# A written timetable for the last 14 node tiles, and nine weight turns moved into the slice attention

**Profile.** One profiled execution on the slowest core, in us unless ns is written; L12 is line 12 of the kernel. 1 busy time (PEld: TensorE's weight loads), 2 busy tenths in 40 slices (PEclk: granted clock), 3 DMA queues, 4 the chain that ended last, 5 costly groups with the idle time before them and its releaser, 6 DMA issues.

```text
span 2604.6 us, 35525 instructions
## 1 busy us (share of the span) xinstructions
PE 2076.9 (80%) x8924; PEld 1541.7 (59%) x8924; DVE 1553.0 (60%) x3744; ACT 1581.6 (61%) x3866; POOL 1532.6 (59%) x1587
## 2 busy tenths in 40 slices
PE   1678569999999999987553668788788787788699
PEld 0566347777777776765442556566565565565368
DVE  7988976888778777776474234344444444445512
ACT  5431238888888888887553655566566655666410
POOL 0000057777777777777765777777777777774000
PEclk9899769999999999998876988899999888898789
DMA  8220034444444444444453444444444444443142
GB/s 204 69 89 10 30 88 119 124 128 125 126 125 124 125 124 123 127 117 120 132 162 100 121 132 128 129 129 135 129 126 134 128 131 129 125 125 96 48 99 74
DMA packets 145156, 300.23 MB, mean 115 GB/s; under 512 B 31588, under 2 KB 89618, under 8 KB 143087
## 3 DMA queue, kind: packets, MB, share of 16 engines
q0 software_dynamic: 75264, 205.62, 27.5%
q10 hardware_dynamic: 52000, 51.21, 6.5%
q1 hardware_dynamic: 17698, 41.13, 5.8%
HBM read 259.44 MB, written 38.40 MB: 114 GB/s over the span
## 4 chain that ended last, share of the span: by engine, by line
POOL 38%; PE 28%; issue 16%; DVE 14%; ACT 2%; DMA 2%; ACTq 0%; DVEq 0%; SPq 0%; POOLq 0%
POOL whole L713 38%; PE ps L1337 11%; PE ps L1554 3%; DVE arena_a L1631 3%; PE ps L1470 3%; DVE arena_a L1632 3%; PE ps L1475 2%; PE ps L1454 1%; PE ps L1126 1%; PE ps L1482 1%; DMA whole<-table,arena_a 1%; DVE whole L2157 1%; DVE head L2155 1%; DVE lnst L1660 1%; DVE arena_a L1586 1%
## 5 line engine op out<-in xcount | busy, mean ns | idle before, releaser
L713 POOL DMA_INDIRECT whole<-table,arena_a x1568 | 1525.6, 973 | 606.9 <-issue 475.8
L1337 PE MATMUL ps<-whole 128*125 x3968 | 1022.0, 410 | 258.7 <-SPq L617 117.0
L1337 PEld LDWEIGHTS ps<-whole 128*125 128x125 f32 x3968 | 785.1, 203 | 446.2 <-issue 319.8
L1965 DVE TENSOR_TENSOR whole<-ps,whole 125x257 f32 (+1 forms) x496 | 210.3, 424 | 770.4 <-PE ps L1337 741.9
L851 ACT ACTIVATE arena_b<-iota_row,arena_a 128x125 f32<-128x125 f32 (+1 forms) x1496 | 459.1, 387 | 78.6 <-issue 40.8
L853 ACT ACTIVATE whole<-arena_b,ones 128x1000 f32<-128x1000 f32 (+1 forms) x248 | 279.9, 1129 | 8.1
L842 ACT ACTIVATE arena_b<-iota_row,arena_a 128x125 bf16<-128x125 f32 x488 | 153.5, 388 | 33.0 <-issue 25.0
L2019 DVE RECIPROCAL whole<-whole 125x512 f32<-125x512 f32 x50 | 167.7, 3354 | 1.7
L1356 PE MATMUL ps<-arena_b,whole 128*125 128x384 f32 x400 | 156.3, 513 | 0.0
L702 POOL IOTA whole<- 1x992 f32 x1 | 0.9, 947 | 237.6 <-DVEq L1749 237.6
L1047 ACT ACTIVATE whole<-whole 125x512 f32<-125x512 f32 x50 | 31.6, 632 | 163.2 <-DVE whole L2157 163.1
(11 more groups left out here) (425 smaller groups left out, 2986.4 us busy)
## 6 DMA issues: line engine op xcount, KB each, us to landing
whole<-table,arena_a POOLq DMA_INDIRECT x1568
arena_a<-table ACTq DMA_DIRECT2D x100, 125.0 KB
whole<-xn_rows ACTq DMA_DIRECT2D x50, 125.0 KB
mix_rows<-whole ACTq DMA_DIRECT2D x50, 125.0 KB
table<-whole ACTq DMA_DIRECT2D x50, 125.0 KB
arena_b<-in_x_dram ACTq DMA_DIRECT2D x50, 125.0 KB
arena_b<-mix_rows ACTq DMA_DIRECT2D x50, 125.0 KB
x_rows<-whole ACTq DMA_DIRECT2D x50, 125.0 KB
```

Of the source, the lines that this page charges most:

```text
L713: pool.indirect_dma_start(gat[:, GRP * slot + k, 0:D], None, table[l], bass.IndirectOffsetOnAxis(ap=s_dst[:, n:n + 1], axis=0)).then_inc(s ...
L1337: mm = pe.matmul(ps[0:PT, banks[at % len(banks)], 0:width], onehot[:, ROUND * (r % 2) + QS * k + n, :], gat[:, bass.ds(slots[QS * k + n], ...
L1965: dve.tensor_tensor(to, ps[0:PT, banks[at % len(banks)], 0:width].unsqueeze(1), to, ALU.add).then_inc(s("agg_added"), 1)
```

**Old kernel.**

| what | before |
|---|---|
| median of 3 runs | 2613.08 us (2611.42 to 2616.46) |
| profiled execution | 2606.43 us, span 2604.6 us |
| PE busy | 2076.9 us (80%) |
| DVE busy | 1553.0 us (60%) |
| ACT busy | 1581.6 us (61%) |
| POOL busy | 1532.6 us (59%) |
| chain that ended last | POOL 38%, PE 28%, issue 16%, DVE 14% |

**Reference program.**

```python
xn = _layernorm(x)
x = x + _L0_gnn_ref(xn, edge_index, ...) + _L0_mix_ref(xn[None], ...)[0]
x = x + _L0_ffn_ref(_layernorm(x)[None], ...)[0]

def _gnn_layer(x, row, col, W, b, g, beta):          # run twice: layer 0, layer 1
    agg = segment_sum(x[col], row, n)
    h = (x + agg / deg) @ W.T + b
    hn = (h - mu) * rsqrt(var + EPS) * g + beta
    return silu(hn)

def _L0_ffn_ref(x, ...):                             # 8 heads, 64 slices, head size 64
    fx_mid, x_mid = x @ W_fx + b_fx, x @ W_x + b_x
    slice_weights = softmax((x_mid @ W_slice + b_slice) / temp)
    slice_token = einsum("bhnc,bhng->bhgc", fx_mid, slice_weights) / (slice_weights.sum(2) + 1e-5)
    attn = softmax(einsum(slice_token @ W_q, slice_token @ W_k) * SCALE)
    out_x = einsum("bhgc,bhng->bhnc", attn @ (slice_token @ W_v), slice_weights)
    return out_x.reshape(B, N, INNER) @ W_out + b_out
```

**Patch.** The greedy rule still places the steps of the first 36 tiles, with other groups for the statistics and an end of its even pace at tick 170 instead of 215. The steps of tiles 36 to 49 stand at ticks written down in a table, where a tile may pass several steps within a tick; within a tick they are sorted by tile and by need. The turns O of tiles 41 to 49 leave the list: they stand in the slice attention, into bank 7, in the places of the filler matmuls, which go. From tick 236 the row transfers are issued one tick after their step instead of two. Statistics of a group of one tile use three operations instead of seven.

```diff
-GROUPS = [4] * 10 + [3, 2, 2, 1, 1, 1]
+GROUPS = [4] * 9 + [3] * 3 + [2] + [1] * 3
...
-EVEN_UNTIL = 215
+EVEN_UNTIL = 170
 EVEN_PACE = 4
+CLOSE_FROM = 190
+CLOSE_STAGES = "SZVC"
+ORDER_IN_TICK = "UTHBSRZXVQCDLMNWO"
+LATE_FROM, TURNS_FROM, MOVES_FROM = 36, 41, 236
+LATE_TICKS = {"U": (184, 191, 194, 199, 204, 209, 214, 219, 224, 229, 234, 239, 244, 247),
...
+              "H": (189, 194, 197, 201, 207, 211, 216, 221, 225, 231, 235, 241, 245, 247),
...
+              "Z": (200, 200, 202, 214, 214, 215, 226, 226, 228, 236, 236, 242, 245, 247),
+              "X": (201, 202, 203, 215, 218, 218, 227, 227, 230, 238, 238, 243, 246, 247),
+              "V": (206, 218, 231, 240, 244, 246, 247),
...
+              "L": (216, 219, 220, 223, 229, 230, 236, 238, 241, 244, 246, 248, 248, 248),
+              "M": (216, 219, 221, 223, 229, 230, 236, 238, 242, 244, 246, 248, 249, 250),
+              "N": (216, 220, 221, 225, 230, 232, 237, 241, 245, 245, 247, 249, 250, 253),
+              "W": (220, 221, 224, 227, 231, 234, 239, 242, 247, 247, 248, 250, 251, 254),
+              "O": (226, 227, 231, 232, 240)}
...
+    plan = [[item for item in items if first_tile(item) < LATE_FROM] for items in plan]
+    late = {}
+    for st, ticks in LATE_TICKS.items():
+        firsts = [k for k in range(counts[st]) if first_tile((st, k)) >= LATE_FROM]
+        for k, tick in zip(firsts, ticks):
+            late.setdefault(tick, []).append((st, k))
+    for tick, items in late.items():
+        left = sorted(items, key=lambda item: (first_tile(item), ORDER_IN_TICK.index(item[0])))
+        while left:
+            item = next(item for item in left if not any(one in left for one in needed(*item)))
+            left.remove(item)
+            plan[tick].append(item)
+    return plan[:max(late) + 3], at, starts
...
+            def keep_turn(k):
+                act.wait_ge(s("w_turned"), k + 1)
+                act.activation(turned[:, k, :, :], ps[:, 7, 0:4 * PT].rearrange("p (h c) -> p h c", h=2), ACT.Copy).then_inc(s("wT_kept"), 1)
+            keep_turn(TURNS_FROM)
+            keep_turn(TURNS_FROM + 1)
             act.wait_ge(s("tail_made"), 1)
...
-            keep_busy(7, 3)
+            def turn(k):
+                pe.wait_ge(s("wT_kept"), k)
+                for j in range(4):
+                    mm = pe.transpose(ps[:, 7, j * PT:(j + 1) * PT], ffw[:, k, j // 2, j % 2 * P:(j % 2 + 1) * P], ident[0:PT, 0:PT])
+                mm.then_inc(s("w_turned"), 1)
+            turn(TURNS_FROM)
+            turn(TURNS_FROM + 1)
             pe.wait_ge(s("tail_fed"), FED["tok"])
             pe.wait_ge(s("ffn_loaded"), 11 * 16)
-            pe.wait_ge(s("wT_kept"), NT)
...
-            keep_busy(7, 2)
+            turn(TURNS_FROM + 2)
             pe.wait_ge(s("tail_kept"), 2)
...
+            def mean_var_one(t):
+                link(dve.bn_aggr(one_stats[:, :], lnst[:, t, :]))
+                dve.tensor_scalar(cols[:, 0, t:t + 1], one_stats[:, 1:2], LN_EPS, None, ALU.add).then_inc(s("var_ready"), 1)
+                link(dve.tensor_copy(mean[:, t:t + 1], one_stats[:, 0:1]))
```

More of the change, by code:

```diff
@@ L119, in second_layer_plan @@
     while nxt["O"] < NT:
-        even = tick < EVEN_UNTIL
+        close = tick >= CLOSE_FROM
         dve_room = 2.4 if tick < NQ else 3.5
         pe, dve, items = 0.0, 0.0, []
-        for st in STAGES:
+        for st in STAGES + tuple(CLOSE_STAGES if close else ""):
             while nxt[st] < counts[st]:
@@ L132, in second_layer_plan @@
                     need.append((group_first[st], group_of[k]))
-                if st in room and k >= room[st][0]:
-                    need.append((room[st][1], k - room[st][0]))
-                if any(at.get(one, tick) >= tick for one in need):
+                latest = tick if close and st in CLOSE_STAGES else tick - 1
+                if any(at.get(one, tick + 1) > latest for one in need):
+                    break
+                if st in room and k >= room[st][0] and at.get((room[st][1], k - room[st][0]), tick) >= tick:
                     break
@@ L138, in second_layer_plan @@
                     break
-                if st not in "SRVQ" and k and tick - at[st, k - 1] < (EVEN_PACE if even else 1):
+                if st not in "SRVQ" and k and tick - at[st, k - 1] < (EVEN_PACE if tick < EVEN_UNTIL else 1):
                     break
@@ L148, in second_layer_plan, with first_tile, needed @@
         tick += 1
-    return plan, at, starts
+    def first_tile(item):
+        return starts[item[1]] if item[0] in "SRVQ" else item[1]
+    def needed(st, k):
+        need = [(st, k - 1)]
+        if st in AFTER:
+            need.append((AFTER[st], k))
+        if st in last_of:
+            need.append((last_of[st], starts[k] + GROUPS[k] - 1))
+        if st in group_first:
+            need.append((group_first[st], group_of[k]))
+        return need
+    plan = [[item for item in items if first_tile(item) < LATE_FROM] for items in plan]
[11 more added lines that the diff above has]
+    return plan[:max(late) + 3], at, starts
 PLAN, AT, GROUP_START = second_layer_plan()
 FLAT = [item for items in PLAN for item in items]
-LOGITS_AHEAD = {k: sum(st == "L" for st, _ in FLAT[:FLAT.index(("O", k))]) for k in range(NT)}
+LOGITS_AHEAD = {k: sum(st == "L" for st, _ in FLAT[:FLAT.index(("O", k))]) for k in range(TURNS_FROM)}
 TURNS_AHEAD = {k: sum(st == "O" for st, _ in FLAT[:FLAT.index(("L", k))]) for k in range(NT)}
@@ L159, with moved_at @@
 ROOTS = {item: n + 1 + 1 + len(FIRST_GROUPS) for n, item in enumerate([i for i in FLAT if i[0] in "SV"])}
+def moved_at(tick):
+    before = lambda n, lo, hi: PLAN[tick - n] if lo <= tick - n < min(hi, len(PLAN)) else []
+    return before(2, 0, MOVES_FROM) + before(1, MOVES_FROM, len(PLAN))
 def summed_by(k):
@@ L374, in gps_kernel @@
         rank_cols = sb("rank_cols", [NT, 3])
+        one_stats = sb("one_stats", [PT, 2])
         ones = sb("ones", [P, P])
@@ L1075, in _ @@
                             second_step(st, k)
-                        for st, k in PLAN[tick - 2] if tick >= 2 else []:
+                        for st, k in moved_at(tick):
                             move_rows(st, k)
@@ L1087, in _ @@
             act.activation(beta_row, ps[0:1, 6, :], ACT.Copy).then_inc(s("tail_kept"), 1)
+            keep_turn(TURNS_FROM + 2)
             act.wait_ge(s("tail_made"), 2)
             act.activation(stok, ps[0:HD, 0, :], ACT.Copy).then_inc(s("tail_kept"), 1)
+            keep_turn(TURNS_FROM + 3)
             act.wait_ge(s("tail_made"), 3)
@@ L1092, in _ @@
                 act.activation(dst, ps[0:HD, 1 + k, :], ACT.Copy).then_inc(s("tail_kept"), 1)
+            keep_turn(TURNS_FROM + 4)
+            keep_turn(TURNS_FROM + 5)
             act.wait_ge(s("shifted"), NT + 1)
             act.activation(attn, attn, ACT.Exp, scale=HD ** -0.5).then_inc(s("exp_done"), 1)
+            keep_turn(TURNS_FROM + 6)
             act.wait_ge(s("tail_made"), 5)
             act.activation(attnT, ps[0:HD, 5, :], ACT.Copy).then_inc(s("tail_kept"), 1)
+            keep_turn(TURNS_FROM + 7)
             act.wait_ge(s("tail_made"), 6)
@@ L1101, in _ @@
                                ps[0:HD, 6, :].rearrange("p (h c) -> p h c", c=HD)[:, hh:H:2, :], ACT.Copy).then_inc(s("tail_kept"), 1)
+            keep_turn(TURNS_FROM + 8)
             act.wait_ge(s("tail_made"), 7)
@@ L1512, in _ @@
             mm.then_inc(s("tail_made"), 1)
-            keep_busy(7, 1)
+            turn(TURNS_FROM + 3)
             pe.wait_ge(s("tail_kept"), 3)
@@ L1520, in _ @@
             mm.then_inc(s("tail_made"), 1)
-            keep_busy(7, 2)
+            turn(TURNS_FROM + 4)
             pe.wait_ge(s("tail_kept"), 6)
@@ L1526, in _ @@
             mm.then_inc(s("tail_made"), 1)
-            keep_busy(7, 4)
+            turn(TURNS_FROM + 5)
+            turn(TURNS_FROM + 6)
             pe.wait_ge(s("tail_fed"), FED["attn"])
@@ L1532, in _ @@
             mm.then_inc(s("tail_made"), 1)
-            keep_busy(7, 1)
+            turn(TURNS_FROM + 7)
             pe.wait_ge(s("tail_kept"), 7)
@@ L1538, in _ @@
             mm.then_inc(s("tail_made"), 1)
-            keep_busy(7, 1)
+            turn(TURNS_FROM + 8)
             pe.wait_ge(s("tail_kept"), 9)
@@ L2059, in first_steps @@
                             do.wait()
-                            mean_var(first_group(g))
+                            if FIRST_GROUPS[g] == 1:
+                                mean_var_one(FIRST_START[g])
+                            else:
+                                mean_var(first_group(g))
                         if VAR_HALF[g] + 2 == half:
@@ L2126, in second_step @@
                         do.wait()
-                        mean_var(group_tiles(k))
+                        if GROUPS[k] == 1:
+                            mean_var_one(GROUP_START[k])
+                        else:
+                            mean_var(group_tiles(k))
                     if st in ("R", "Q"):
```

**Predicted.** The prediction took the drain behind the last quad to set the end: 34 to 39 us saved there, less 5 us for a later last quad and 2 us in the attention, net about 29 us: 2584 us, range 2564 to 2604 us.

**Outcome.** The edit saved 2.2% of the run time.

The changed kernel takes 2553.38 us (median of 4 runs, 2552.28 to 2554.38) against 2612.90 us: ratio 0.9782, 95% interval 0.9767 to 0.9796, so 2.2% faster. The two profiled executions stand 52.2 us apart (spans of 2552.4 and 2604.6 us); this is the part that traces can explain.

What follows compares the result with a forecast made beforehand.

Steps and rivals of the forecast that it cites:

- A later last quad: Ahead of the drain: four tiles' logits and steps moved before the last quad delay it, charged 5 us.
- two windows of TensorE: Ahead of the last quad: TensorE at times full, 15.00 of 15 us, at times waiting, 11.41 of 15 us.
- A drain of 40 to 45 us: From the last quad's sum to the last W: 40 to 45 us, 34 to 39 us less than before.
- the first half of the last tile's chain: In the drain, before the second root: about as long as the second half, with two table loads of 1.28 us each.
- the second half: In the drain, last tile from the second root to the end of W: 17.5 us in the kernel before.
- the 5 to 10 us for the two tiles beside it: In the drain: two other tiles left over beside the last tile add 5 to 10 us to its chain.
- 2 us for the attention: Slice attention: 2 us more, as some turns wait for copies and fillers no longer hold the clock.
- the output products: Behind the slice attention: 86.6 us before; the products after 2514.66 us were expected to stay untouched.
- Nine turns leave the drain: In the drain: nine turn transposes go, part of the drain's predicted 34 to 39 us gain; no separate size given.
- The strongest way to the other side: Ticks 184 to 247: engines' lists wait, 0.7 us a tick, 45 us in all; about 2625 us. Chance slower: 0.07.

**Why the prediction was wrong.**

The direction was right and so was the place, but the predicted 2584 us, with a range of 2564 to 2604 us, lay 31 us above the measured 2553.4 us. The main cause of the measured outcome is that less work is left to do when the last block of gathered rows has been summed. With the steps C to W of four tiles put back behind that point in the changed kernel, in the order of before, the kernel took 2578.3 us: ratio 0.9886 in place of 0.9782, some 27 of the 57 us. The rest, 1.14 points or some 30 us, came with the list ahead of that point, and part of it is work left over too. A kernel that leaves as many logits over as the one before, has the last tile behind the others too and the turns in the attention, but keeps the new list up to there, took 2576.2 us (ratio 0.9880), while the list of before with only the turns moved took 2611.7 us (1.0007). By their traces, 31 us apart, 11 us of that lie in sums that follow the last gather sooner, and 13 us between the last sum and the first logits, where norm and SiLU steps of several tiles are no longer left over.

Step by step:

- **"A later last quad", charged with 5 us: wrong in sign.** The last quad ended 7.9 us earlier (2391.4, not 2399.3 us), though the last gather ended 2.0 us later. The prediction took two windows of TensorE, full in one and waiting in the other, and concluded that work moved ahead must delay the sums. But between 2160 and 2300 us TensorE was busy for 108 of 140 us, at a granted clock of 0.85; with the new list it was busy for 122 us at 0.95 and made 500 matmuls in place of 413. The charge itself was about right: under the new list the last sum came at 2393.8 and 2394.0 us with the four tiles' logits ahead of it (two kernels) and at 2385.1 to 2390.9 us with them left over (three kernels), so moving them cost 3 to 9 us (by single traces, whose last gathers lie up to 7 us apart). What was not seen is that the quads of before trailed for another reason, which lies in what its list did ahead of them: with as many logits left over, six sums were still to be added when its last gather ended, and the last came at 2400.1 us (2402.0 us, again behind six, with the turns moved); under the new list two or three sums were left with those logits left over, and three in the changed kernel (five with the turns put back, whose gathers ended 6 us earlier). This step missed by 13 us.
- **A drain of 40 to 45 us: mis-sized.** From the last quad to the end of W it measured 28.3 us, from 79 us: 4.4 us to the mean of the last tile, 7.9 us from there to its second root (2395.8 to 2403.7 us) and 16.0 us from the second root to the end of W. The wrong term is the first half of the last tile's chain, set at "about as much" as the second half, 17.5 us, with two table loads in it. It took 12.3 us even from the last quad on, and neither load is on the chain: both ran while VectorE worked (2400.12 to 2401.40 and 2401.87 to 2403.15 us). In the kernel before, both stood on the chain, and from the last tile's H (2450.2 us) to the load of its second root it was still only 10.6 us. The second term is the 5 to 10 us for the two tiles beside it, of which nothing was seen: the second half, 16.0 us, was near its estimate with those tiles included. Of the table loads, the Trainium skill, page "ScalarE activation tables: per-element evaluation and per-set limits", section "What a function is on this engine", says that two functions in different sets are one table load, 1283 ns, apart; the four loads in this drain agree with a mean of 1283 ns each. This step missed by 12 to 17 us.
- **2 us for the attention: right in kind, too small.** It took 3.9 us more, and the output products, which the prediction called untouched, 2.6 us more, as the turns, with waits between them, did not hold TensorE's clock as the fillers did: 0.59, not 0.84. How much that costs depends on when the clock falls: with the turns moved in the list of before it was 0.54 and the attention took 41.5 us, with the last tile earlier as well 0.74 and 35.2 us. With the turns put back behind the last logits and the fillers in the attention again, the kernel took 2549.8 us, ratio 0.9779 against 0.9782. This step missed by 4.5 us, the other way.
- **Nine turns leave the drain, as one source of the gain: no gain shown.** Moved alone, in the list of before, they changed nothing: 2611.7 us, ratio 1.0007 (0.9992 to 1.0023). By the trace the drain lost 7.8 us and the attention and the products took 7.8 us more.
- **The strongest way to the other side, lists that wait for each other by 0.7 us a tick, did not come.** Over 2160 to 2300 us all engines were busier than before.

Together the steps miss 20 to 26 us. About 7 us more are no step of it: the profiled execution of before took 2606.4 us, below the median of 2613.1 us from which the gain was taken off.

A second explanation, formed on the two traces, was not borne out as the main cause: that the kernel before lost its time because the last tile's steps stood behind six tiles' logits. With the last tile in front of the six the changed kernel with seven tiles left took 2578.3 us, with it behind them 2576.2 us. In the list of before, an earlier place of the last tile did give some 12 us (2611.7 to 2598.4 us); of the 15.0 us between the two traces, 7.5 lie in the drain and 6.3 in the attention, at a higher clock (0.74, not 0.54). So in that list the order is worth at most some 12 us.

What stays open: how the part ahead of the last sum divides between the order of the steps, the statistics (other groups, fewer operations), the earlier row transfers and the granted clock. They changed together in every run.

**What to carry to other kernels.**

Look first at what is left when the last input has been taken in: a step that an engine can still do beside the stream can cost less there than behind it (here four tiles' last steps delayed the last sum by 3 to 9 us and, left behind it, made the kernel some 27 us longer). Judge the room for it over the whole stretch in which it can be done, at the clock that was granted there, not by one full window close to the end. Moving work out of a drain into a later stage whose steps wait for one another gives back only what that stage hides: here nine turns took 7.8 us off the drain and put 7.8 us on the stages behind it.

**What the runs showed of the hardware.**

Transposes in place of filler matmuls did not keep TensorE's clock up: with nine turns between the steps of the attention the granted clock was 0.59 on average, and 0.50 from 2435 to 2465 us, the lower of its two levels (1.2 of 2.4 GHz); its last 14 products took 6.28 us; with the fillers, in the kernel with the turns put back, the clock was 0.96 and they took 3.23 us. When the clock fell differed between kernels with the same turns: some 8 us behind the end of W in the changed kernel, some 17 us in the one whose last tile stood earlier in the list of before, whose attention took 35.2 us in place of 40.2. And a fuller list went with a higher clock: 0.95 at 122 us busy of 140, against 0.85 at 108 us, with 21% more matmuls in 13% more busy time.
